# A gated cross-attention and ternary feed-forward kernel: one quarter of the first scores behind the next transposes, the tanh of the gates and the tanh coefficient in earlier places

## The chip, the cores and the metric

The kernel runs on the 8 cores of one Trainium2 chip. Every core runs the same program on its own 4 of the 32 sequences, and no core waits for another. The metric is the device time in microseconds of the slowest core. Each core has TensorE (PE, with its weight loads PEld), VectorE (DVE), ScalarE (ACT), GpSimd (POOL) and SyncE (SP), each working through its own instructions in the order in which they are written; they meet at semaphores. A change in the order of one engine's instructions therefore is a change in what stands behind what.

## The reference, cut to what matters

```python
x = x + tanh(g_xattn) * xattn(layernorm(x), ctx, mask)      # 32 x 100 x 512, ctx 32 x 361 x 512
x = x + tanh(g_ffn) * ffn(layernorm(x), w1, w3, w2)

def xattn(h, c, mask):
    scores = h @ c.T / sqrt(512)            # masked to -1e30
    return softmax(scores) @ c              # zero where a sequence has no valid key
def ffn(x, w1, w3, w2):                     # hidden 1365, weights rounded to -1, 0, 1 times mean|w|
    return (silu(x @ w1q.T) * (x @ w3q.T)) @ w2q.T
```

## The kernel before, in words

A core has four sequences k = 0 to 3. For each, VectorE takes mean and variance of x k (`stats1`) and subtracts the mean (`center1`, line 533, into xh); TensorE transposes the result in four pieces of 128 columns (`x1T`, line 622), ScalarE copies the four out of PSUM (line 432, into xT1), and TensorE multiplies with the loaded, transposed context (`scores`, line 660): four float32 matmuls of 361 columns, one for each 128 of the 512 features, each of which the trace shows as two, so 8 in a row of the profile. They accumulate on top of the mask. VectorE takes the row maximum (`max`, lines 536 and 539), ScalarE the exponential (`exp`, line 446), TensorE transposes the probabilities (`PT`), ScalarE copies them out, and TensorE multiplies with the context (`readout`, line 646). `gate` (GpSimd, line 373) is the tanh of the first gate where a sequence has a valid key; `alpha` (VectorE, lines 543 and 546) is that gate over the softmax sum, and `res` (line 553) adds readout times alpha to x. A second normalisation (`stats2`, `norm2`) and transposition (`x2T`, with the float16 parts `x2hi` by ScalarE, line 437, and `x2lo` by VectorE, line 570) follow.

The feed-forward weights are loaded in pieces, their absolute sums taken by ScalarE and VectorE (`sum`, lines 412 and 518), added over the partitions by TensorE (`total`), and `mean` makes the scale. `round` (ScalarE, line 421) writes integers into a ring, and `clip` (VectorE, line 524) limits them to -1, 0 and 1. `half` (lines 505 and 507) makes from the mean of w1 the factor c_tanh, which the first tanh of the feed-forward (line 462) needs. The first multiplication, h1 (line 729), comes for chunks 0 to 2 in two parts: `up1_early` for sequences 0 to 2, and the rest when `x2lo` of sequence 3 is there. From then on TensorE multiplies to the end: h1, h3 and the last product (line 752).

The order on each engine is written out by hand as tables of steps: `PE_STEPS`, `DVE_STEPS`, `ACT_STEPS`, `POOL_STEPS`, and `LOAD_STEPS` for the one load queue that SP issues. A step waits for its inputs and then issues; what stands behind it in its table waits too. The load queue brings, in this order, x 0, the transposed context 0, x 1, context 1, x 2, the plain context 0 and so on, and after all of them w1 in five pieces (line 305). The first piece of w1 holds chunks 0 to 4, 1280 KB; VectorE's first two sums read it, and they stand ahead of `res` 2 in its table.

TensorE opens with 25 small matmuls on constants (line 609) and has 14 more (`fill`) ahead of the first scores.

Of the kernel before, what the change touches and what calls it, by code (L numbers as in the profile page):

```python
# [31 lines left out]
    ("w1", 0), ("w1", 1), ("w1", 2), ("w1", 3), ("w1", 4), ("w3", 0), ("w3", 1), ("w3", 2), ("w3", 3),  # L32
]
PE_STEPS = [
    ("mask", 0), ("mask", 1), ("x1T", 0), ("fill", 14), ("scores_lo", 0), ("scores_hi", 0), ("x1T", 1), ("scores", 1),
    ("PT", 0), ("mask", 2), ("x1T", 2), ("readout", 0), ("PT", 1), ("mask", 3), ("scores", 2), ("readout", 1), ("cTT", 0),
    ("x1T", 3), ("cTT", 1), ("x2T", 0), ("cTT", 2), ("cTT", 3), ("PT", 2), ("scores", 3), ("readout", 2),
    ("PT", 3), ("x2T", 1), ("last_readout", 0), ("last_readout", 1), ("last_readout", 2), ("x2T", 2),
# [4 lines left out]
    ("stats1", 0), ("center1", 0), ("stats1", 1), ("center1", 1), ("max", 0), ("stats1", 2), ("center1", 2), ("alpha", 0),  # L43
    ("max", 1), ("stats1", 3), ("center1", 3), ("res", 0), ("blocks", 0), ("max", 2), ("stats2", 0), ("norm2", 0), ("alpha", 1), ("res", 1),
    ("stats2", 1), ("blocks", 1), ("norm2", 1), ("alpha", 2), ("x2lo", 0), ("max", 3), ("sum", 2), ("sum", 0), ("res", 2), ("stats2", 2),
    ("x2lo", 1), ("alpha", 3), ("norm2", 2), ("sum", 7), ("res", 3), ("mean", 0), ("x2lo", 2), ("clip", 0), ("half", 0),
    ("stats2", 3), ("clip", 1), ("norm2", 3), ("clip", 2), ("x2lo", 3), ("clip", 3), ("sum", 8),
]
ACT_STEPS = [
    ("x1T", 0), ("x1T", 1), ("exp", 0), ("PT", 0), ("tanh", 0), ("exp", 1), ("x1T", 2), ("PT", 1), ("exp", 2), ("cTT", 0),  # L50
    ("x1T", 3), ("cTT", 1), ("cTT", 2), ("cTT", 3), ("x2T", 0), ("PT", 2), ("exp", 3), ("sum", 1), ("PT", 3),
    ("x2T", 1), ("sum", 3), ("sum", 5), ("sum", 4), ("sum", 6), ("x2T", 2), ("round", 0), ("round", 1),
    ("round", 2), ("x2T", 3), ("round", 3),
# [34 lines left out]
def build_program(nc, BC, S, M, D, H):  # L88
    DC, MC, HC = D // P, -(-M // P), -(-H // P)
# [28 lines left out]
    mask = nc.dram_tensor("mask", [1, BC * M], U8, kind="ExternalInput").ap()  # L118
# [17 lines left out]
    def sb(name, shape, dt=FP32):  # L136
        return es.enter_context(nc.sbuf_tensor(name, shape, dt))
# [36 lines left out]
    x2lo = sb("x2lo", [P, DC, NT], FP16)  # L174
# [15 lines left out]
    alpha = [sb(f"alpha{k}", [S, 1]) for k in range(BC)]  # L190
# [3 lines left out]
    mean = sb("mean", [P, 3])  # L194
    inv = sb("inv", [P, 3])
    half = sb("half", [P, 3])
# [54 lines left out]
    def t_bank(name, k):  # L251
        pos = T_STEPS.index((name, k))
        return Tb_wide[pos % len(Tb_wide)] if pos < WIDE_UNTIL else Tb[pos % len(Tb)]

    def t_before(name, k):

        pos, own = T_STEPS.index((name, k)), t_bank(name, k)
        earlier = [step for step in T_STEPS[:pos] if t_bank(*step) is own]
        return earlier[-1] if earlier else None

    def t_released(name, k):

        return {"x1T": xT1_ready, "PT": probT_ready, "x2T": x2lo_ready, "cTT": cTT_ready}[name], k + 1
# [35 lines left out]
    with es, nc.Block() as block:  # L299
# [307 lines left out]
        def _(pe):  # L607
            def warm_up(bank_=Rb):
                pe.matmul(bank_[:, 0:2 * P], shares[:, :].bitcast(FP16)[:, 0:P], shares[:, :].bitcast(FP16),  # L609
                          start=True, stop=True)  # L610
# [6 lines left out]
            def transposes(name, k, tiles, ready, value):  # L617
                if t_before(name, k):
                    pe.wait_ge(*t_released(*t_before(name, k)))
                pe.wait_ge(ready, value)  # L620
                for j, tile in enumerate(tiles):
                    last = pe.transpose(t_bank(name, k)[:, j * S:(j + 1) * S], tile, ident[0:S, 0:S])  # L622
                last.then_inc(t_ready, 1)

            def total(n):

                first, end = sums_of(n)
                for made, engine in ((asum_act, "act"), (asum_dve, "dve")):
                    if any(m == n and by == engine for m, _, _, by in SUMS):
                        pe.wait_ge(made, sums_by(engine, n))  # L630
                if n:
                    pe.wait_ge(tot_read, n)
                else:
                    pe.wait_ge(*attention_done(Sb))
                pe.matmul(Sb[:, 0:end - first], shares[:, :], asum[:, first:end], start=True, stop=True)\
                    .then_inc(tot_ready, 1)

            def readout(k, m):

                i = k % 2  # L640
                if m == 0:
                    pe.wait_ge(cn_loaded[k], 16)
                    pe.wait_ge(probT_ready, k + 1)
                    if k >= 2:
                        pe.wait_ge(x1_ready, k - 1)
                last = pe.matmul(readout_bank[i][0:S, :], probT[i][0:m_rows[m], m, :], cn[k][0:m_rows[m], m, :],  # L646
                                 start=m == 0, stop=m == MC - 1)
                if m == MC - 1:
                    last.then_inc(readout_ready, 1)

            def scores(k, first, end):
                i = k % 2
                if first == 0:
                    pe.wait_ge(xT1_ready, k + 1)
                for c in range(first, end):
                    if k >= LOADED_T:
                        pe.wait_ge(cTT_ready, (k - LOADED_T) * DC + c + 1)
                    elif c == 0 or c == DC // 2 and k in CT_HALVES:
                        pe.wait_ge(cT_loaded[k][1 if c else 0], 16)
                    last = pe.matmul(score_bank[i][0:S, 0:M], xT1[i][:, c, :], cT[k][:, c, :], start=False, stop=c == DC - 1)  # L660
                if end == DC:
                    last.then_inc(scores_ready, 1)

            def masked(k):

                if k == 0:
                    pe.wait_ge(ones_ready, 1)
                if k >= 2:
                    pe.wait_ge(prob_ready, k - 1)
                pe.wait_ge(bias_ready, k + 1)  # L670
                pe.matmul(score_bank[k % 2][0:S, 0:M], ones_row[0:1, 0:S], bias[0:1, k * M:(k + 1) * M], start=True, stop=False)

            def step(name, k):
                i = k % 2
                if name == "x1T":
                    transposes(name, k, [xh[k][:, c * P:(c + 1) * P] for c in range(DC)], xh1_ready, k + 1)
                elif name == "fill":
                    for _ in range(k):
                        warm_up()
                elif name == "late_fill":  # L680
                    for _ in range(k):
                        warm_up(Ub[0])
                elif name == "mask":
                    masked(k)
                elif name == "scores":
                    scores(k, 0, DC)
                elif name == "scores_lo":
                    scores(k, 0, DC // 2)
                elif name == "scores_hi":
                    scores(k, DC // 2, DC)  # L690
                elif name == "cTT":

                    b, d = LOADED_T + k // DC, k % DC
                    if t_before(name, k):
                        pe.wait_ge(*t_released(*t_before(name, k)))
                    pe.wait_ge(cn_loaded[b], 16)
                    for m in range(MC):
                        last = pe.transpose(t_bank(name, k)[:, m * P:m * P + m_rows[m]], cn[b][0:m_rows[m], m, d * P:(d + 1) * P],
                                            ident[0:m_rows[m], 0:m_rows[m]])
                    last.then_inc(t_ready, 1)  # L700
                elif name == "PT":
                    transposes(name, k, [prob[i][:, m * P:(m + 1) * P] for m in range(MC)], prob_ready, k + 1)
                elif name == "readout":
                    for m in range(MC):
                        readout(k, m)
                elif name == "last_readout":
                    readout(BC - 1, k)
                elif name == "x2T":
                    transposes(name, k, [xh[k][:, c * P:(c + 1) * P] for c in range(DC)], xh2_ready, k + 1)
                elif name == "total":  # L710
                    total(k)
                elif name == "up1_early":
                    up(0, k, 0, (BC - 1) * S)
# [21 lines left out]
            for name, k in PE_STEPS:  # L735
                step(name, k)
# [79 lines left out]
```

## Time and profile before

| | us |
|---|---|
| median of 2 runs | 89.5 |
| lowest and highest run | 88.89 and 90.1 |
| the profiled execution's own time | 89.04 |
| its span on the slowest core, core 6 | 87.0 |
| its spans on all cores | 86.3 to 87.0 |

The span is from the first to the last instruction of a core. The rest of the profiled execution's time, about 2 us, lies around it.

```profile
PE 80.1 (92%) x480; PEld 48.7 (56%) x480; DVE 56.4 (65%) x124; ACT 47.0 (54%) x82; POOL 22.8 (26%) x43
PE   5997969999999999768999999999999999999980
DMA  1989999999999999998999616665300000001322
```

The first line gives each engine's busy time, its share of the span and its number of instructions. The other two cut the span into 40 slices of 2.2 us; a digit is the busy share in tenths. TensorE is nearly always busy, and the load engines are full for the first half.

### The profile page before, as it was taken

How to read it: one execution, taken by the hardware profiler on the slowest of the kernel's cores; microseconds unless marked ns; L12 is line 12 of the kernel's file. 1: busy time of each engine (PE TensorE's matmuls, PEld its weight loads, DVE VectorE, ACT ScalarE, POOL GpSimd, SP SyncE). 2: the span in 40 equal slices, each digit the busy share in tenths (PEclk: the TensorE clock that was granted, in tenths of full speed). 3: DMA queues.
4: the chain of work that ended last, by engine and by line, in shares of the span. 5: the costliest groups of instructions: out<-in, count | busy, mean ns of one | idle time of the engine just before them, and what ended most of it. 6: DMA issues, size and time to landing. Idle time of an engine off the chain costs nothing.

```text
span 87.0 us, 1397 instructions; the slowest of 8 cores (86.3 to 87.0 us)
## 1 busy us (share of the span) xinstructions
PE 80.1 (92%) x480; PEld 48.7 (56%) x480; DVE 56.4 (65%) x124; ACT 47.0 (54%) x82; POOL 22.8 (26%) x43
## 2 busy tenths in 40 slices
PE   5997969999999999768999999999999999999980
PEld 3775445545396443536755566555655666665670
DVE  0340637592789699985699989999599744502350
ACT  2310050350366399691899999994958599200000
POOL 5981244300172102002000000000789625600000
PEclk9999999999999999999999999999999999999999
DMA  1989999999999999998999616665300000001322
GB/s 11 215 212 265 308 305 280 345 308 333 385 337 308 298 302 356 335 307 263 365 350 356 243 31 101 100 93 65 10 0 8 0 0 0 0 8 69 119 94 94
DMA packets 12712, 16.48 MB, mean 189 GB/s; under 512 B 9057, under 2 KB 9954, under 8 KB 12066
## 3 DMA queue, kind: packets, MB, share of 16 engines
q1 hardware_dynamic: 12560, 16.40, 62.7%
q8 instruction: 4, 0.07, 0.3%
q10 hardware_dynamic: 146, 0.00, 0.1%
q14 instruction: 2, 0.02, 0.0%
HBM read 14.76 MB, written 0.82 MB: 179 GB/s over the span
## 4 chain that ended last, share of the span: by engine, by line
PE 52%; DMA 26%; SPq 8%; DVE 7%; issue 3%; ACT 1%
PE Ub L729 29%; DMA w_region<-w 26%; PE Ub L752 13%; PE Rb L729 5%; PE Sb L752 4%; SPq L315 3%; SPq L309 3%; DVE x2lo L570 2%; DVE x_rows L553 2%; DVE asum L518 2%; SPq L312 1%; DVE bn L478 1%; ACT x2hi L437 1%; PE Ub L622 0%; DVE x_in L603 0%
## 5 line engine op out<-in xcount | busy, mean ns | idle before, releaser
L729 PE MATMUL Ub<-x2hi,wq 128*128 128x400 f16 (+3 forms) x88 | 25.5, 310 | 1.3 <-DVE x2lo L570 1.0
L729 PE MATMUL Ub<-x2lo,wq 128*128 128x400 f16 (+3 forms) x88 | 25.6, 310 | 0.0
L393 POOL TENSOR_TENSOR w_region<-gf,w_region 128x400 f16<-128x400 f32 (+1 forms) x11 | 10.4, 973 | 25.1 <-ACT w_region L469 25.1
L729 PEld LDWEIGHTS Ub<-x2hi,wq 128*128 128x128 f16 (+1 forms) x88 | 8.8, 101 | 6.6 <-DVE x2lo L570 1.6
L752 PE MATMUL Ub<-w_region,w_raw 128*128 128x400 f16 (+5 forms) x88 | 12.2, 291 | 0.0
L729 PEld LDWEIGHTS Ub<-x2lo,wq 128*128 128x128 f16 (+1 forms) x88 | 8.7, 100 | 4.4
L752 PEld LDWEIGHTS Ub<-w_region,w_raw 128*128 128x128 f16 (+1 forms) x88 | 8.2, 98 | 4.4
L478 DVE BATCH_NORM_STATS2 bn<-x_in 100x6 f32<-100x512 f32 x4 | 2.8, 692 | 8.7 <-DMA x_in<-x 8.7
L469 ACT ACTIVATE w_region<-gf 128x400 f16<-128x400 f32 (+1 forms) x11 | 5.5, 530 | 2.9 <-DVE gf L595 2.9
L609 PE MATMUL Rb<-shares 128*128 128x256 f16 x39 | 6.0, 323 | 1.0 <-POOL shares L345 1.0
L377 POOL TENSOR_TENSOR rs<-mv,power 100x1 f32<-100x1 f32 x4 | 2.2, 559 | 16.6 <-DVE mv L482 16.6
L432 ACT ACTIVATE xT<-Ub 128x400 f32<-128x400 f32 x4 | 2.0, 499 | 7.9 <-PE Ub L622 7.9
L421 ACT ACTIVATE q_ring<-w_region,inv 128x512 int16<-128x512 f32 (+3 forms) x6 | 6.1, 1050 | 0.2 <-DVE inv L499 0.2
L524 DVE TENSOR_SCALAR wq<-q_ring 128x1536 f16<-128x1536 int16 (+3 forms) x10 | 4.8, 478 | 2.2 <-ACT q_ring L421 2.1
L660 PE MATMUL Ub<-ctx_t_region,xT 128*100 128x361 f32 x16 | 5.2, 469 | 0.8 <-DMA ctx_t_region<-ctx_t 0.8
L462 ACT ACTIVATE th<-Ub,c_tanh 128x400 f32<-128x400 f32 (+1 forms) x10 | 5.7, 608 | 0.3 <-PE Ub L729 0.3
L421 ACT ACTIVATE q_ring<-ctx_t_region,inv 128x1536 int16<-128x1536 f32 (+1 forms) x4 | 5.7, 1457 | 0.2 <-DVE inv L499 0.2
L421 ACT ACTIVATE q_ring<-w_raw,inv 128x1536 int16<-128x1536 f32 (+1 forms) x4 | 5.8, 1453 | 0.0
L660 PE MATMUL Sb<-ctx_t_region,xT 128*100 128x361 f32 x16 | 5.3, 474 | 0.5 <-DMA ctx_t_region<-ctx_t 0.5
L646 PE MATMUL Rb<-ctx_n_region,probT 128*100 128x512 f32 (+1 forms) x12 | 5.5, 596 | 0.2 <-issue 0.2
L609 PEld LDWEIGHTS Rb<-shares 128*128 128x128 f16 x39 | 4.4, 116 | 2.1 <-POOL shares L345 1.0
L646 PE MATMUL Ub<-ctx_n_region,probT 128*100 128x512 f32 (+1 forms) x12 | 5.5, 596 | 0.0
(86 smaller groups left out, 130.4 us busy)
## 6 DMA issues: line engine op xcount, KB each, us to landing
ctx_n_region<-ctx_n SPq DMA_DIRECT2D x4, 768.0 KB, 16.0
ctx_t_region<-ctx_t SPq DMA_DIRECT2D x3, 722.0 KB, 9.9
w_raw<-w SPq DMA_DIRECT2D x2, 1024.0 KB, 24.9
ctx_t_region<-w SPq DMA_DIRECT2D x2, 1024.0 KB, 18.6
w_region<-w SPq DMA_DIRECT2D x1, 1280.0 KB, 22.5
x_in<-x SPq DMA_DIRECT2D x4, 224.0 KB, 8.9
w_region<-w SPq DMA_DIRECT2D x1, 768.0 KB, 23.5
resT<-x_blocks SPq DMA_DIRECT2D x12, 64.0 KB, 2.2
```

Of the source, the lines that this page charges most:

```text
L309: sp.dma_start(x_in[0:SR, k * D:(k + 1) * D], x[k]).then_inc(x_loaded[k], 16)
L393: pool.tensor_tensor(glo[own, c, :], gf[c % HRING][own, :], ghi[own, c, :], ALU.subtract).then_inc(glo_ready, 1)
L421: act.activation(q_ring[:, i % QRING, 0:at_col(n, b) - a * CW], w_raw[n][:, a * CW:at_col(n, b)], ACT.Identity, scale=inv[:, n:n + 1]).the ...
L462: act.activation(th[c % HRING][own, :], Ub[c % NU][own, 0:NT], ACT.Tanh, scale=c_tanh[own, :]).then_inc(th_ready, 1)
L469: act.activation(ghi[own, c, :], gf[c % HRING][own, :], ACT.Copy).then_inc(ghi_ready, 1)
L478: dve.bn_stats(bn[k][:, :], src).then_inc(bn_chain, 1)
L524: dve.tensor_scalar(wq[n][:, a * CW:at_col(n, b)], q_ring[:, i % QRING, 0:at_col(n, b) - a * CW], 1.0, -1.0, ALU.min, ALU.max).then_inc(wq ...
L609: pe.matmul(bank_[:, 0:2 * P], shares[:, :].bitcast(FP16)[:, 0:P], shares[:, :].bitcast(FP16), start=True, stop=True)
L646: last = pe.matmul(readout_bank[i][0:S, :], probT[i][0:m_rows[m], m, :], cn[k][0:m_rows[m], m, :], start=m == 0, stop=m == MC - 1)
L660: last = pe.matmul(score_bank[i][0:S, 0:M], xT1[i][:, c, :], cT[k][:, c, :], start=False, stop=c == DC - 1)
L729: last = pe.matmul(Ub[pos % NU][0:cols, first:end], wq[n][:, at:at + cols], part[:, d, first:end], start=d == 0 and part is x2hi, stop=d = ...
L752: last = pe.matmul(Yb[i][:, 0:end - first], wq[2][own, at:at + P], part[own, c, first:end], start=c == 0 and part is ghi, stop=c == HC - 1 ...
```

## The change

Three tables get another order, and the step for the first scores is cut elsewhere.

- On TensorE the scores of sequence 0 were two halves that followed each other. Now they are three quarters, then the transposes of x 1, then the last quarter.
- On VectorE `half` 0 stood behind `clip` 0 and now stands ahead of it.
- On ScalarE the tanh of the two gates stood behind the copy of the transposed probabilities 0 and now stands ahead of the first exponential.

```diff
 PE_STEPS = [
-    ("mask", 0), ("mask", 1), ("x1T", 0), ("fill", 14), ("scores_lo", 0), ("scores_hi", 0), ("x1T", 1), ("scores", 1),
+    ("mask", 0), ("mask", 1), ("x1T", 0), ("fill", 14), ("scores_3", 0), ("x1T", 1), ("scores_4", 0), ("scores", 1),
...
-    ("x2lo", 1), ("alpha", 3), ("norm2", 2), ("sum", 7), ("res", 3), ("mean", 0), ("x2lo", 2), ("clip", 0), ("half", 0),
+    ("x2lo", 1), ("alpha", 3), ("norm2", 2), ("sum", 7), ("res", 3), ("mean", 0), ("x2lo", 2), ("half", 0), ("clip", 0),
...
 ACT_STEPS = [
-    ("x1T", 0), ("x1T", 1), ("exp", 0), ("PT", 0), ("tanh", 0), ("exp", 1), ("x1T", 2), ("PT", 1), ("exp", 2), ("cTT", 0),
+    ("x1T", 0), ("x1T", 1), ("tanh", 0), ("exp", 0), ("PT", 0), ("exp", 1), ("x1T", 2), ("PT", 1), ("exp", 2), ("cTT", 0),
...
-                elif name == "scores_lo":
-                    scores(k, 0, DC // 2)
-                elif name == "scores_hi":
-                    scores(k, DC // 2, DC)
+                elif name == "scores_3":
+                    scores(k, 0, DC - 1)
+                elif name == "scores_4":
+                    scores(k, DC - 1, DC)
```

TensorE at the first scores, before. Sb is the PSUM bank of scores 0; the transposes of x 1 read xh and write Ub.

```order
L609 MATMUL Rb<-shares 128x256 x14
L660 MATMUL Sb<-ctx_t_region,xT_0 100x361 x4
L622 MATMUL Ub<-ident,xh 128x100 x4
L660 MATMUL Ub<-ctx_t_region,xT_1 100x361 x4
L622 MATMUL Ub<-ident,prob 128x100 x3
```

And with the change:

```order
L609 MATMUL Rb<-shares 128x256 x14
L660 MATMUL Sb<-ctx_t_region,xT_0 100x361 x3
L622 MATMUL Ub<-ident,xh 128x100 x4
L660 MATMUL Sb<-ctx_t_region,xT_0 100x361
L660 MATMUL Ub<-ctx_t_region,xT_1 100x361 x4
L622 MATMUL Ub<-ident,prob 128x100 x3
```

One matmul of the four has moved behind the transposes; nothing else on the engine has.

VectorE at the first clip, between the last instructions of `x2lo` 2 and `stats2` 3, as a difference:

```order
 L499 RECIPROCAL inv<-mean 128x1
 L570 SCALAR_TENSOR_TENSOR x2lo<-Ub,x2hi 128x4x100
-L524 TENSOR_SCALAR wq<-q_ring 128x512
 L505 TENSOR_SCALAR half<-mean 128x1
 L507 TENSOR_SCALAR c_tanh<-half 128x1
+L524 TENSOR_SCALAR wq<-q_ring 128x512
 L478 BN_STATS bn_3<-x_rows 100x6
```

The clip has moved behind the two small instructions, which need only the mean.

ScalarE at the first exponential, as a difference:

```order
 L432 ACTIVATE xT_0<-Ub 128x400
 L432 ACTIVATE xT_1<-Ub 128x400
+L430 ACTIVATE tgates<-gates_sb 128x2
 L446 ACTIVATE prob,rsum<-Sb,nmax,rs_0 100x361
 L434 ACTIVATE probT<-Ub 128x300
-L430 ACTIVATE tgates<-gates_sb 128x2
```

The tanh has moved ahead of an exponential and a copy. GpSimd and SP issue what they issued before, in the same order.

## Rows read from the trace of the kernel before

**Rows 1.** Spans of the cores and their mean granted TensorE clock.

```profile
core 0: 86.8 us, clock 1.000
...
core 5: 86.6 us, clock 1.000
core 6: 87.0 us, clock 1.000
```

**Rows 2.** Chain of work that ended last, core 6: start, us, what.

```profile
8.13 22.50 DMA w_region<-w
...
39.55 1.18 PE Ub L729 x8
...
42.34 5.29 PE Ub L729 x48
```

**Rows 3.** The same chain on core 0.

```profile
1.00 5.51 PE Rb L609 x25
...
7.56 1.53 PE Rb L609 x14
9.09 2.43 PE Sb L660 x8
...
12.46 2.68 PE Ub L660 x8
...
29.16 2.59 PE Ub L646 x6
31.86 0.76 DVE x_rows L553
```

**Rows 4.** Timeline of TensorE, core 6: start, us, instructions, [idle before, releaser].

```profile
8.25 2.65 PE L660 MATMUL Sb<-ctx_t_region,xT 128*100 128x361 f32 x8 [0.52 <-DMA ctx_t_region<-ctx_t]
10.82 0.56 PE L622 MATMUL Ub<-ident,xh 100*128 100x100 f32 x4
12.18 2.65 PE L660 MATMUL Ub<-ctx_t_region,xT 128*100 128x361 f32 x8 [0.80 <-DMA ctx_t_region<-ctx_t]
```

**Rows 5.** Timeline of VectorE, core 6, at 10 to 13 us.

```profile
10.28 0.48 DVE L533 TENSOR_SCALAR xh<-x_in,mv 100x512 f32<-100x512 f32 x1
...
13.01 0.69 DVE L478 BATCH_NORM_STATS2 bn<-x_in 100x6 f32<-100x512 f32 x1 [1.29 <-DMA x_in<-x]
```

**Rows 6.** Timeline of VectorE, core 0.

```profile
8.98 0.49 DVE L533 TENSOR_SCALAR xh<-x_in,mv 100x512 f32<-100x512 f32 x1
```

**Rows 7.** Timelines of VectorE and TensorE, core 5, at the transposes of x 1.

```profile
10.56 0.49 DVE L533 TENSOR_SCALAR xh<-x_in,mv 100x512 f32<-100x512 f32 x1
...
11.19 0.51 PE L622 MATMUL Ub<-ident,xh 100*128 100x100 f32 x4
```

**Rows 8.** Core 2: issue of w1, and KB and us from issue to landing.

```profile
8.17 4.32 SPq L305 DMA_DIRECT2D w_region<-w  x5
...
w_region<-w SPq DMA_DIRECT2D x1, 1280.0 KB, 21.0
```

**Rows 9.** Timeline of VectorE, core 2, at the first two sums.

```profile
30.03 1.80 DVE L518 TENSOR_REDUCE asum<-w_region 128x1 f32<-128x512 f32 x2
```

**Rows 10.** Timeline of VectorE, core 6, at the first clip.

```profile
37.70 0.29 DVE L524 TENSOR_SCALAR wq<-q_ring 128x512 f16<-128x512 int16 x1 [0.32 <-ACT q_ring L421]
37.91 0.14 DVE L505 TENSOR_SCALAR half<-mean 128x1 f32<-128x1 f32 x1
...
38.16 0.68 DVE L478 BATCH_NORM_STATS2 bn<-x_rows 100x6 f32<-100x512 f32 x1
...
39.16 0.28 DVE L524 TENSOR_SCALAR wq<-q_ring 128x512 f16<-128x512 int16 x1
```

**Rows 11.** Core 6: timelines of ScalarE and GpSimd at the tanh and the first gate; the gates' load (KB, us to landing).

```profile
15.44 0.20 ACT L430 ACTIVATE tgates<-gates_sb 128x2 f32<-128x2 f32 x1
...
15.73 0.30 POOL L373 TENSOR_SCALAR gate<-smax,tgates 100x1 f32<-100x1 f32 x1 [0.37 <-ACT tgates L430]
...
gates_sb<-gates ACTq DMA_DIRECT2D x1, 1.0 KB, 7.0
```

## The prediction

> **What bounds the kernel now.** I read the spans of the cores first. They lie close together, from 86.3 to 87.0 us, with the granted clock at 1.000 everywhere [rows 1]. So the time is that of whichever core happens to be last, and an edit pays only by what it does for that one. Core 6 is last, with 0.2 us over core 0.
>
> Then the chain of waits, on two cores. On core 6 it goes through the load queue: the first piece of w1 is issued at 8.13 us and lands 22.50 later, at 30.63, and from there VectorE and TensorE run to a point at 42.34 behind which TensorE multiplies without a break that matters [rows 2]. On core 0 the chain has no transfer in it. It is TensorE from the first instruction: opening matmuls, scores 0 at 9.09, scores 1 at 12.46, the readout at 29.16, and then VectorE's `res` 2 at 31.86 [rows 3]. The reader is to see two different bounds of the same stage: loaded weights on one core, TensorE's own row of work on the other. Seven of the eight cores read like core 0. Up to the start of the feed-forward TensorE's work follows itself so closely on these that a delay or a gain at 12 us arrives at 30 us in full.
>
> **The transposes inside scores 0.** The transposes of x 1 stood behind all 8 records of scores 0. They also need xh 1. Scores 1 needs their copy, which ends in a gap of TensorE. With a quarter of scores 0 moved behind them, they can begin a quarter earlier: 2.43 / 4 = 0.61 us [rows 3], if xh 1 is there.
> - Core 0: xh 1 ends at 8.98 + 0.49 = 9.47 [rows 6], long before. The whole 0.61 is won. The moved quarter lies beside ScalarE's copy: on core 0 scores 1 starts 12.46 - (9.09 + 2.43) = 0.94 behind scores 0 [rows 3], for the four transposes and the copy. The transposes' record is 0.56 long, pipelined [rows 4], and 0.56 + 0.61 = 1.17 would overrun by 0.23 if nothing overlapped. Each record of a group overlaps the next, so I take no overrun; as a bound the gain is 0.38 to 0.61.
> - Core 5: xh 1 ends at 10.56 + 0.49 = 11.05 and the transposes started at 11.19 [rows 7]. On core 6 0.06 lie between the two [rows 4, 5], so 11.19 - 11.11 = 0.08 is won, the least of the cores like core 0.
> - Core 6: xh 1 ends at 10.76 and the transposes began at 10.82 already [rows 4, 5]. Nothing is won there, and scores 1 waits for its own context, which ended an idle time of 0.80 [rows 4]. The quarter of 0.61 goes into that idle time.
>
> What is later is scores 0 itself, by up to 1.0 us on core 6: transposes from 10.82, the quarter behind them, done at about 11.9 instead of 10.9. Behind it in VectorE's table stand `max` 0 and then `stats1` 2. That row starts at 13.01 after 1.29 of idle for x 2 [rows 5], so `max` 0 was done at 11.72 and may be 1.29 late at no cost. The first exponential is late by the same 1.0, but the transposes of its result stand behind scores 1, which lasts to 12.18 + 2.65 = 14.83 [rows 4]. Cost: nothing.
>
> Does the 0.61 of core 0 live? The next thing that could hold it is w1, since two sums stand ahead of `res` 2. The tightest of the cores that win the whole 0.61 is core 2: the piece lands at 8.17 + 21.0 = 29.2 [rows 8] and the sums start at 30.03 [rows 9], 0.8 us to spare. So it lives there. On core 6 the piece lands at 30.63 and nothing ahead of it counts.
>
> **The tanh ahead of the exponential.** It costs ScalarE 0.20 us [rows 11], beside its wait for the maximum, hence nothing; the gates have landed 7.0 us after their issue, which is ScalarE's second instruction [rows 11], long before 11 us. It gives `gate` 0 back the 0.37 us for which GpSimd stood idle [rows 11]; then `alpha` 0, `max` 1 and the second exponential come 0.37 sooner. But TensorE takes that result only behind readout 0, to which it came without waiting on any core. Worth nothing in the sum. It is a margin that the earlier TensorE of the other cores uses up in part.
>
> **The coefficient ahead of the first clip.** VectorE stood idle for 0.32 us before `clip` 0, waiting for the rounding, and then did `half` and c_tanh between 37.91 and 38.16, ahead of `stats2` 3 [rows 10]. Now these 38.16 - 37.91 = 0.25 us lie in the idle 0.32. `clip` 0 stays at 37.70, `stats2` 3 starts at 37.91. Behind it everything is on the path, on every core: `clip` 1 at 39.16 [rows 10] releases the matmul at 39.55, behind which stand the transposes of x2 3, their copy and `x2lo` 3, which releases the point at 42.34 [rows 2]. The clip's end at 39.44 and TensorE's start at 39.55 say that the clip ends that wait. TensorE itself is free only 0.28 earlier, which just leaves room for 0.25. Gain 0.25, with 0.28 as its ceiling and 0 as its floor should the pair push the clip back.
> The rows show a VectorE instruction starting 0.08 before the one ahead of it ends: `half` at 37.91 against the clip's end at 37.99 [rows 10]. The Trainium skill (VectorE: DVE Perf Modes, section "The DRAIN you can't avoid") states that the next op does not start until the pipe is empty. By that rule `clip` 0 would be at about 37.71 and `stats2` 3 at 38.00, a gain of 0.16 and a sum of 88.9. I go by the rows.
>
> **The sum**, against the profiled execution's 89.04 us. Core 6: 0 + 0 - 0.25, a span of 86.7. Core 0: 86.8 - 0.61 - 0.25 = 85.9. Core 5: 86.6 - 0.08 - 0.25 = 86.3. The slowest is still core 6: 89.04 - 0.25 = 88.8. The median of the runs is 89.5, 0.46 above the profiled one, with 88.89 and 90.1 as its two members; scatter between executions is larger than the term.
>
> **The rivals.**
> - *No late weights.* What speaks for it: only on core 6 does a load stand in the chain; core 2 has the same piece at 29.2 [rows 8]. In an execution where no core is that late, the last core is the one with the least gain from the transposes, 86.3 by core 5, so 0.7 less than 87.0: 88.4. Against: with eight cores loading at once one late core may be the rule. Chance 0.27.
> - *Nothing arrives.* The change does not do what it says where `clip` 0 is pushed back or the weights are late on another core too: 89.0. Chance 0.12.
> - *Slower, by the clock.* On core 6 TensorE now stands idle from about 10.2, at the end of the third quarter, to 10.82, where it had none. Were the clock to fall there, the price is in the opening matmuls: 25 in 5.51 us on core 0, against 14 in 1.53, so 0.220 each against 0.109 [rows 3], 2.8 us lost in such a stretch. Core 6 has room before w1: from scores 1 to `res` 2 core 0 takes 31.86 - 12.46 = 19.4 [rows 3], which from 12.18 gives 31.6, and the two sums end at 30.63 + 1.8 = 32.4 [rows 2, 9]. So it decides from 0.8 + 0.25 on, and the time would be 89.04 - 0.25 + 2.8 - 0.8 = 90.8, over the kernel before. Against: idle of 0.52 and 0.80 stood at this very place at a clock of 1.000 [rows 1, 4], and the idle time in total does not grow. Chance 0.05.
> The Trainium skill (TensorE: Matmul & The Clock Gate, section "Part 4: PE-mode transpose") says that transposes do not count as busy for the clock; by that rule the stretch is thinner than it looks. The rows show the clock kept with the same transposes and more idle time at once.
>
> **How the numbers follow.** Forecast 0.53 at 88.8, the rivals 0.27, 0.12 and 0.05, 0.03 for what I have not thought of. Runs of the kernel before lie from 0.15 below to 1.06 above the profiled one. From 88.8 - 0.15, and 88.4 - 0.2 for the first rival, to 88.8 + 1.06: 88.2 to 89.9. About 2% is what a measurement of this kernel can tell from no change, 1.8 us. No case but the clock comes near it and even that reads 1.75: slower by over 2% 0.03, faster by over 2% 0.03, for two favourable executions against an unfavourable median before, and 0.94 within.
>
> **What would show it.** Transposes of x 1 starting three quarters into scores 0 on core 0's kind, with scores 1 about 0.6 earlier; on a core with late x 1 an idle time before them instead. VectorE: `half` directly behind `x2lo` 2, `clip` 0 still ended by the rounding, `stats2` 3 0.2 us behind it. The distance from `x2lo` 2 to the first full-width matmul shorter by 0.25 on every core. The prediction is wrong if that distance is unchanged, if scores 1 starts behind the moved quarter and not behind the copy, or if opening-like slow matmuls stand after 10.8 us.

## The result, and the profile after

| | us |
|---|---|
| after, median of 43 runs | 88.74 (88.31 to 89.85) |
| before, median of 42 runs | 88.94 (88.68 to 90.2) |
| ratio | 0.9964, 95% interval 0.9948 to 0.9981 |

The change makes the kernel faster by 0.3 us, give or take 0.15: inside the 2% that count as no change, and outside zero. Ratios here and below leave out executions in which one die of the chip ran at a lower clock or the time was over 1.5% above the fastest, the profiled one (89.85 us, the longest of all, clock 1.000 on all cores) among them, so that a median need not follow its ratio to the last digit. Nothing below rests on the time of that execution; what it shows on core 6 is shown again by others further down. Its spans:

```profile
core 0: 86.0 us, clock 1.000
core 1: 85.5 us, clock 1.000
core 2: 85.9 us, clock 1.000
core 3: 85.0 us, clock 1.000
core 4: 85.6 us, clock 1.000
core 5: 86.4 us, clock 1.000
core 6: 87.8 us, clock 1.000
core 7: 85.6 us, clock 1.000
```

Six cores are under 86.1, where before none of the eight was under 86.3, and the last one is later than core 6 was [rows 1]. Over all executions whose cores were recorded the same shows. Below, "mean core" is the mean span over all cores and the executions compared, "last core" the median over those executions of their longest span. Before, the mean core had 86.42 us and the last core 86.9 (31 executions, beside the first experiments); after, the mean core has 86.01 and the last one 86.7 (43). So 0.4 was taken from a core on average, and 0.2 from the last.

**The transposes.** TensorE's timeline on core 0 of the kernel before, start, us, instructions:

```profile
8.93 2.60 PE L660 MATMUL Sb<-ctx_t_region,xT 128*100 128x361 f32 x8
11.37 0.51 PE L622 MATMUL Ub<-ident,xh 100*128 100x100 f32 x4
12.46 2.68 PE L660 MATMUL Ub<-ctx_t_region,xT 128*100 128x361 f32 x8 [0.59 <-ACT xT L432]
```

And on core 2 with the change:

```profile
8.94 1.99 PE L660 MATMUL Sb<-ctx_t_region,xT 128*100 128x361 f32 x6
10.76 0.56 PE L622 MATMUL Ub<-ident,xh 100*128 100x100 f32 x4
11.16 0.77 PE L660 MATMUL Sb<-ctx_t_region,xT 128*100 128x361 f32 x2
11.92 2.68 PE L660 MATMUL Ub<-ctx_t_region,xT 128*100 128x361 f32 x8
```

The transposes start 1.82 behind scores 0, where before it was 2.44; scores 1 starts 1.16 behind them. From scores 0 to scores 1 that is 2.98 instead of 3.53; on cores 1, 4 and 7, whose x 1 was a little earlier, it is 2.92 or 2.93. That is the gain of 0.6. On core 6 the same rows read:

```profile
9.09 2.04 PE L660 MATMUL Sb<-ctx_t_region,xT 128*100 128x361 f32 x6 [0.71 <-DMA ctx_t_region<-ctx_t]
12.62 0.56 PE L622 MATMUL Ub<-ident,xh 100*128 100x100 f32 x4 [1.49 <-DVE xh L533]
13.02 0.77 PE L660 MATMUL Sb<-ctx_t_region,xT 128*100 128x361 f32 x2
13.78 2.68 PE L660 MATMUL Ub<-ctx_t_region,xT 128*100 128x361 f32 x8
```

TensorE stands idle for 1.49 us, with the quarter behind it that could have filled 0.6 of them. The chain of waits of this core says for what:

```profile
1.65 9.27 DMA x_in<-x
10.94 0.70 DVE bn L478
...
12.08 0.50 DVE xh L533
12.62 0.56 PE Ub L622 x4
```

x 1 landed at 10.92, on the other cores between 7.75 and 9.06. Of w1 this chain has nothing. In the kernel before, core 6 was held by w1 instead [rows 2]. On core 5 scores 1 waits for its own context, which before it did on core 6 alone:

```profile
12.36 2.65 PE L660 MATMUL Ub<-ctx_t_region,xT 128*100 128x361 f32 x8 [0.56 <-DMA ctx_t_region<-ctx_t]
```

There it starts 4.10 behind scores 0, later than the 3.53 of the kernel before. On core 4 there is a wait that stood on no core of the kernel before, ahead of the first readout:

```profile
15.10 2.82 PE L646 MATMUL Ub<-ctx_n_region,probT 128*100 128x512 f32 x6 [0.29 <-DMA ctx_n_region<-ctx_n]
```

There the plain context 0 landed at 15.05, and the readout starts 4.01 behind scores 1 instead of 3.55.

**The coefficient.** VectorE on core 6, the lines that answer to [rows 10]:

```profile
37.82 0.55 DVE L570 SCALAR_TENSOR_TENSOR x2lo<-Ub,x2hi 128x400 f16<-128x400 f32 x1
38.29 0.14 DVE L505 TENSOR_SCALAR half<-mean 128x1 f32<-128x1 f32 x1
38.47 0.15 DVE L507 TENSOR_SCALAR c_tanh<-half 128x1 f32<-128x1 f32 x1
38.69 0.29 DVE L524 TENSOR_SCALAR wq<-q_ring 128x512 f16<-128x512 int16 x1
38.90 0.69 DVE L478 BATCH_NORM_STATS2 bn<-x_rows 100x6 f32<-100x512 f32 x1
...
39.91 0.28 DVE L524 TENSOR_SCALAR wq<-q_ring 128x512 f16<-128x512 int16 x1
```

The idle time before the clip is filled, and `stats2` 3 comes 0.21 behind `clip` 0, where it came 0.46 behind it. The chain ends this stage with

```profile
42.46 0.58 DVE x2lo L570
43.09 5.29 PE Ub L729 x48
```

which answers to the 42.34 of [rows 2]. (The prediction calls this point the first full-width matmul; the matmuls that begin there are still the narrow ones of sequence 3, and the full width follows 1.07 later.) Before, `x2lo` 2 was

```profile
36.82 0.56 DVE L570 SCALAR_TENSOR_TENSOR x2lo<-Ub,x2hi 128x400 f16<-128x400 f32 x1
```

From `x2lo` 2 to that point there are 43.09 - 37.82 = 5.27 us, before 42.34 - 36.82 = 5.52. The same 5.52 and 5.27, to 0.01, stand on all eight cores of either kernel. The clip is not pushed back: it starts 0.87 behind `x2lo` 2, before 0.88.

**The tanh.** ScalarE on core 1:

```profile
11.36 0.20 ACT L430 ACTIVATE tgates<-gates_sb 128x2 f32<-128x2 f32 x1
12.39 0.65 ACT L446 ACTIVATE prob<-Sb,nmax,rs 100x361 f32<-100x361 f32 x1 [0.83 <-DVE nmax L539]
...
16.02 0.65 ACT L446 ACTIVATE prob<-Ub,nmax,rs 100x361 f32<-100x361 f32 x1 [1.10 <-DVE nmax L539]
```

It lies ahead of a wait of 0.83. The second exponential starts 4.50 behind scores 1 (16.02 - 11.52), before 4.89; over the eight cores it is 4.19 to 5.23, the longest on core 4 with its late readout. The readout that needs its result starts 9.31 or 9.32 behind scores 1 in both where no load holds the first readout (cores 1, 2 and 6 of the changed kernel).

### The profile page after: what moved, and what is told of

The parts are those of the page before. It is cut to its first block, busy times and chain, and to the rows that moved or that the text cites. A ratio compares the mean times of both kernels' runs of the same rounds, so it can differ in the third digit from the quotient of the medians.

```text
span 87.8 us, 1397 instructions; the slowest of 8 cores (85.0 to 87.8 us)
## 1 busy us (share of the span) xinstructions
PE 80.8 (92%) x480; PEld 48.9 (56%) x480; DVE 56.3 (64%) x124; ACT 46.9 (53%) x82; POOL 22.6 (26%) x43
## 4 chain that ended last, share of the span: by engine, by line
PE 74%; DMA 11%; DVE 8%; issue 2%; SPq 1%; ACT 1%; DVEq 0%
PE Ub L729 29%; PE Ub L752 13%; DMA x_in<-x 11%; PE Ub L646 6%; PE Ub L660 6%; PE Rb L729 5%; PE Sb L752 4%; PE Sb L660 4%; PE Ub L622 3%; PE Rb L646 3%; DVE x2lo L570 2%; DVE x_rows L553 2%; DVE bn L478 2%; PE Ub L698 1%; ACT x2hi L437 1%
## 5 line engine op out<-in xcount | busy, mean ns | idle before, releaser
L609 PE MATMUL Rb<-shares 128*128 128x256 f16 x39 | 6.6, 346 | 1.0 <-POOL shares L345 1.0
L622 PE MATMUL Ub<-ident,xh 100*128 100x100 f32 x32 | 4.2, 255 | 1.5 <-DVE xh L533 1.5
```

## The experiments

Each comes with its ratio to the kernel before, measured on the same chip. The theory at the start: the coefficient is worth 0.25 us on every core, the transposes up to 0.6 on the cores with early loads and nothing on the last one, the tanh nothing.

### One part at a time

`e1_half` has the coefficient ahead of the clip and nothing else.

```diff
-    ... ("mean", 0), ("x2lo", 2), ("clip", 0), ("half", 0),
+    ... ("mean", 0), ("x2lo", 2), ("half", 0), ("clip", 0),
```

> The kernel before with only the tanh coefficient ahead of the first clip. Theory A (the coefficient's 0.25 us were on the path of every core): the time from the start of x2lo of sequence 2 to the first full-width matmul is 5.27 instead of 5.52 on every core, and the time falls by 0.25 us, ratio 0.997. Theory B (the clip is pushed back or something else holds the same point): that distance stays at 5.5 and the ratio is 1.000.

`e2_transposes` has the transposes inside scores 0 alone (the first hunk and the last of the change's diff).

> The kernel before with only the transposes of x 1 inside scores 0. Theory A (the slowest core is one whose loads are late, which gains nothing from them): scores 1 starts 0.5 us earlier on cores with early x 1 and the time falls by no more than 0.1 us, ratio 0.999 to 1.000. Theory B (TensorE's own row of work bounds the slowest core): the time falls by 0.3 to 0.5 us, ratio 0.994 to 0.997. Theory C (the moved quarter outlasts ScalarE's copy by 0.06 us, and where x 1 is late nothing pays for it): ratio 1.000 to 1.001.

`e3_tanh` has the tanh ahead of the first exponential alone.

> The kernel before with only the tanh of the gates ahead of the first exponential. Theory A (the gate was never waited for on the path): the second exponential comes 0.4 to 1 us earlier, scores 2 do not, and the ratio is 1.000. Theory B (the copy of the transposed x 2, which stands behind that exponential, bounds scores 2 on some core): ratio 0.997 to 0.999.

`e4_all` is the changed kernel again, on the chip of these three.

> The changed kernel again, beside its parts on the same chip. If the parts add up, its gain is the sum of those of the three kernels of this call: by theory A of each 0.25 to 0.35 us, ratio 0.996 to 0.997; if they replace each other it is no more than the largest of them.

| | median us | ratio | 95% interval | mean core | last core, median |
|---|---|---|---|---|---|
| before | 88.93 | | | 86.42 | 86.9 |
| `e1_half` | 88.66 | 0.9972 | 0.9949 to 0.9995 | 86.22 | 86.6 |
| `e2_transposes` | 89.03 | 1.0009 | 0.9987 to 1.003 | 86.25 | 87.0 |
| `e3_tanh` | 88.93 | 0.9999 | 0.9968 to 1.0031 | 86.41 | 86.9 |
| `e4_all` | 88.96 | 1.0004 | 0.9976 to 1.0033 | 86.00 | 86.9 |

The coefficient brings 88.93 x 0.0028 = 0.25 in the time, 0.20 on the mean core and 0.3 on the last. The distance from `x2lo` 2 to the point behind it says the same: 5.27 on all eight cores of `e1_half`, 5.52 on those of `e2_transposes` and `e3_tanh`, to 0.01. Core 6 of `e1_half`:

```profile
36.34 0.56 DVE L570 SCALAR_TENSOR_TENSOR x2lo<-Ub,x2hi 128x400 f16<-128x400 f32 x1
41.60 0.22 PE L729 MATMUL Ub<-x2hi,wq 128*128 128x100 f16 x1 [0.18 <-DVE x2lo L570]
```

The transposes bring 0.17 to the mean core and nothing to the last one; theory B, TensorE's own row of work, fell. The ratio alone would leave room for theory C, a cost where x 1 is late. The traces do not: from the landing of x 1 to scores 1 there are 13.78 - 10.92 = 2.86 us on core 6 of the changed kernel, and 12.29 - 9.43 = 2.86 on core 6 of `e1_half`, where no quarter stands between. The tanh brings nothing: the second exponential comes 3.54 to 4.38 behind scores 1 instead of 4.89, the readout of its result 9.31 or 9.32 behind as before.

`e4_all` missed what was expected of it, 0.996 to 0.997. Its mean core is where the 43 runs have it, but the time is 0.2 above them, with intervals that barely overlap, and 0.3 above `e1_half`, which has only a part of the change. In 9 of its 11 executions the last core is over 0.7 us behind the middle ones, in 16 of the 43. So it drew late cores more often than the others; whether by chance is not shown. Its mean core, 0.42 below the kernel before, is about the sum of the parts (0.20 and 0.17); its time is not. The last core of its profiled execution (86.9 us), TensorE:

```profile
8.48 2.04 PE L660 MATMUL Sb<-ctx_t_region,xT 128*100 128x361 f32 x6 [0.41 <-DMA ctx_t_region<-ctx_t]
11.79 0.56 PE L622 MATMUL Ub<-ident,xh 100*128 100x100 f32 x4 [1.27 <-DVE xh L533]
```

and that of `e2_transposes` (core 3, 86.6 us):

```profile
8.41 2.04 PE L660 MATMUL Sb<-ctx_t_region,xT 128*100 128x361 f32 x6 [0.62 <-DMA ctx_t_region<-ctx_t]
11.24 0.56 PE L622 MATMUL Ub<-ident,xh 100*128 100x100 f32 x4 [0.79 <-DVE xh L533]
```

It is the same picture as core 6 above, on another core each time: the last core is one on which x 1 was late, here at 10.09 and 9.55. In `e3_tanh`, with the old order on TensorE, it was so too: x 1 landed at 10.28 on its last core, core 6.

### The tanh inside the whole change

```diff
-    ("x1T", 0), ("x1T", 1), ("tanh", 0), ("exp", 0), ("PT", 0), ("exp", 1), ...
+    ("x1T", 0), ("x1T", 1), ("exp", 0), ("PT", 0), ("tanh", 0), ("exp", 1), ...
```

> The changed kernel with the tanh of the gates back behind the transposes of the probabilities, its place in the kernel before; the other two parts stay. Theory that the tanh is worth nothing: the readout of sequence 0 starts 3.55 us behind scores 1 on cores whose context 0 is there, as with the tanh moved, and the ratio to the kernel before is that of the changed kernel, 0.996 within 0.003. Rival, that the earlier TensorE uses up the margin that the tanh gives: the distance from scores 1 to the second sequence's readout grows by 0.1 to 0.4 us on the cores whose scores 1 starts first, and the ratio is 0.999 or more. In the kernel before the second exponential started at 17.36 on core 0, in the changed one at 16.35.

Measured: 88.69 us, ratio 0.998 (0.9952 to 1.0009), mean core 85.93. The second exponential starts 4.89 behind scores 1 again, the second readout 9.32 behind it as ever (4.86 and 9.29 on core 7). The margin is used up nowhere: without the tanh's move the transposes of the second probabilities still had time. The ratio's interval alone would leave room for the rival; the unchanged distances do not.

### Where the quarter goes

`e6_halves` puts x 1's transposes in the middle of scores 0: two halves around them.

```diff
-                    scores(k, 0, DC - 1)
+                    scores(k, 0, DC // 2)
...
-                    scores(k, DC - 1, DC)
+                    scores(k, DC // 2, DC)
```

> The changed kernel with the scores of sequence 0 cut in two halves instead of three quarters and one, the transposes of x 1 between them. Theory A (the quarter fills the gap of ScalarE's copy to 0.1 us, a half outlasts it): on cores with early x 1 scores 1 start 1.6 behind the transposes and not 1.10, which takes back all of the earlier start, and on cores with late x 1 scores 1 come 0.5 us later: ratio 0.998 to 1.002. Theory B (the scores take up no time that counts): ratio 0.996.

Measured: 89.24 us, ratio 0.9997 (0.9959 to 1.0035). TensorE on its last core, core 6:

```profile
8.84 1.43 PE L660 MATMUL Sb<-ctx_t_region,xT 128*100 128x361 f32 x4
11.38 0.56 PE L622 MATMUL Ub<-ident,xh 100*128 100x100 f32 x4 [1.11 <-DVE xh L533]
11.78 1.38 PE L660 MATMUL Sb<-ctx_t_region,xT 128*100 128x361 f32 x4
12.99 2.59 PE L660 MATMUL Ub<-ctx_t_region,xT 128*100 128x361 f32 x8
```

Scores 1 starts 1.62 behind the transposes on all eight cores, against 1.10 to 1.16 with the quarter. The half outlasts the copy by 0.5 and holds scores 1; the quarter does not. Of that, 0.1 comes back at the readout (3.46 behind scores 1 instead of 3.55). Where x 1 is late the half costs 0.5, where it is early the transposes come 0.5 sooner than with the quarter and nothing is won. The interval of the ratio holds what either theory expected; it is the distances that decide for A.

### x 1 ahead of the first context

If late x 1 is the trouble, load it first. `e5_x1_first`:

```diff
-    ("x", 0), ("cT", 0), ("x", 1), ("cT", 1), ...
+    ("x", 0), ("x", 1), ("cT", 0), ("cT", 1), ...
...
-    ... ("fill", 14), ("scores_3", 0), ("x1T", 1), ("scores_4", 0), ("scores", 1),
+    ... ("fill", 14), ("x1T", 1), ("scores", 0), ("scores", 1),
```

> The changed kernel with x 1 loaded ahead of the transposed context 0, and the transposes of x 1 whole, ahead of scores 0. Theory A (the slowest core is one whose x 1 lands late, and the change could do nothing for it): x 1 lands by 6 us, scores 1 wait for their context or follow scores 0 directly, and the time falls by another 0.3 to 0.5 us against the changed kernel, ratio to the kernel before 0.991 to 0.994. Theory B (it is late loading in general, whichever tensor): context 0 lands 0.7 later instead and the ratio stays at 0.996 to 0.998. Theory C (four more transposes ahead of scores 0 put them 0.4 later on the cores without late loads): those cores come to 86.3 and the ratio is 0.996.

`e9_x1_first_fill8` also cuts the fillers, ("fill", 4), ("x1T", 1), ("fill", 4).

> As the one before it, with 8 of the 14 fill matmuls, four on either side of the transposes of x 1. Theory A (on cores whose loads are early the fill, which ends at 8.9 to 9.1, holds scores 0): scores 0 start 0.5 us earlier there and no later elsewhere, those cores come to 85.7 and the ratio is 0.989 to 0.993. Theory B (the slowest core waits for loads, not for the fill): as the one before, within 0.1 us. Theory C (less work ahead of the wait lets the clock fall): scores 0 take over 3.5 us instead of 2.4 and the ratio is over 1.01.

Measured: 89.31 us, ratio 1.0018 (0.9986 to 1.0051), and 90.06 us, 1.01 (1.0051 to 1.0149). x 1 now lands at 4.2 to 5.4 us, context 0 at 8.8 to 9.4 in `e5_x1_first` and 9.0 to 9.9 in `e9_x1_first_fill8`, instead of 7.0 to 9.0: scores 0 starts 0.13 to 0.23 behind it on every core. The lateness is not gone, it stands at the other tensor, and behind that at w1. VectorE on core 3 of `e5_x1_first`, the last one with 87.8 us:

```profile
30.96 1.81 DVE L518 TENSOR_REDUCE asum<-w_region 128x1 f32<-128x512 f32 x2 [0.54 <-DMA w_region<-w]
32.69 0.74 DVE L553 SCALAR_TENSOR_TENSOR x_rows<-Ub,alpha,x_in 100x512 f32<-100x512 f32 x1
```

And on core 4 of `e9_x1_first_fill8`, the last one with 87.9 us:

```profile
30.87 1.81 DVE L518 TENSOR_REDUCE asum<-w_region 128x1 f32<-128x512 f32 x2 [0.68 <-DMA w_region<-w]
```

Theory A of either run fell, and theory B's 0.996 to 0.998 was too good. Why fewer fillers cost another 0.7 us in the second (five executions compared) is not shown; the clock did not do it at scores 0, which took 2.65 us there (core 4) as on core 6 of the kernel before [rows 4].

### The plain context 0

The after profile shows a readout waiting for context 0. In `e7_cn0_early` the last third of the plain context 0 is loaded behind all other contexts, so that what the first readout needs lands sooner. It leaves out part of the attention of sequence 0, whose readout uses the first block of the context in place of the last.

```diff
+                    end = (MC - 1) * D if k == 0 else MC * D
...
-                last = pe.matmul(..., cn[k][0:m_rows[m], m, :],
+                last = pe.matmul(..., cn[k][0:m_rows[m], 0 if k == 0 else m, :],
```

> The changed kernel with one third of the plain context 0 loaded at the end of the contexts, and the readout of sequence 0 taking the first third for the last (so the attention of sequence 0 is not the reference's). Theory A (readout 0 waits for that load on some cores, but on others than the slowest): the distance from scores 1 to readout 0 is 3.55 on every core, where the changed kernel had up to 4.01, and the ratio is that of the changed kernel, 0.996 to 0.997. Theory B (that load is what took the transposes' gain on the slowest core): ratio 0.992 to 0.994.

Measured: 88.78 us, ratio 0.9974 (0.9942 to 1.0006), the last core's median 86.7 as in the changed kernel. The readout stands 3.54 to 3.55 behind scores 1 on all eight cores, so the wait is gone, and the time is where it was. The wait costs single cores up to 0.5 us; by itself it does not make the last core.

### No wait for x 1 at all

Up to here two theories explain that the last core gains nothing from the transposes. Theory A: it is a core with late x 1. Theory B: the whole loading keeps TensorE on a short lead, and when one transfer no longer holds it, the next does. `e10_x0_for_x1` takes sequence 1's first layernorm from x 0's data, in the changed kernel, and `e11_before_x0_for_x1` in the kernel before. Both leave out sequence 1's own scores.

```diff
-                    dve.wait_ge(x_loaded[k], 16)
-                    stats(k, rows(k), bn1, mv1, stats1, float(D))
+                    dve.wait_ge(x_loaded[0 if k == 1 else k], 16)
+                    stats(k, rows(0 if k == 1 else k), bn1, mv1, stats1, float(D))
```

> The changed kernel, but the first layernorm of sequence 1 takes its statistics and its centred rows from x 0's data, so that nothing waits for x 1 before the residual of sequence 1; what this leaves out is sequence 1's own attention scores. Theory A, that the slowest core of an execution is one whose x 1 lands late, so that the transposes' gain does not reach it: now the transposes of x 1 start three quarters into scores 0 on all eight cores, and the time is 88.1 to 88.4 us, ratio 0.991 to 0.994 to the kernel before. Theory B, that the slowest core is late with all of its loads and the next one (context 0 or 1, or w1) holds it as long: time as the changed kernel's, 88.6 to 88.8, ratio 0.996 to 0.998.

> The same edit on the kernel before, where the transposes of x 1 stand behind all of scores 0 (left out again: sequence 1's own attention scores). Theory A and B both expect little here, since on most cores x 1 was there by the end of scores 0: 88.7 to 88.9, ratio 0.997 to 1.000. What tells them apart is the distance to the run before: under A the changed order is 0.5 to 0.8 us ahead (0.25 of the coefficient and 0.3 to 0.6 of the transposes), under B 0.25.

Measured: 88.52 us, ratio 0.9959 (0.9931 to 0.9987), mean core 85.80, last core 86.5; and 88.80 us, ratio 0.999 (0.9968 to 1.0013), mean core 86.38, last core 86.7. The first fell between what A (88.1 to 88.4) and B (88.6 to 88.8) expected. The two stand 0.28 apart, where A wanted 0.5 to 0.8 and B 0.25; each of the two ratios is uncertain by 0.2 to 0.25 us, so the times lean to B and do not exclude A's lower end. The mean core did take the gain: 86.38 - 85.80 = 0.58, of which 0.33 is not the coefficient's. The last one took 0.2, the coefficient's part. TensorE on core 3, the last of the profiled execution of `e10_x0_for_x1` (86.4 us):

```profile
8.43 2.04 PE L662 MATMUL Sb<-ctx_t_region,xT 128*100 128x361 f32 x6 [0.43 <-DMA ctx_t_region<-ctx_t]
10.30 0.51 PE L624 MATMUL Ub<-ident,xh 100*128 100x100 f32 x4
...
11.72 2.65 PE L662 MATMUL Ub<-ctx_t_region,xT 128*100 128x361 f32 x8 [0.30 <-DMA ctx_t_region<-ctx_t]
...
15.91 1.53 PE L648 MATMUL Ub<-ctx_n_region,probT 128*100 128x512 f32 x3 [0.51 <-DMA ctx_n_region<-ctx_n]
```

The transposes follow three quarters of scores 0 without a wait, and then the three contexts hold TensorE in turn: 0.43 before scores 0, 0.30 before scores 1, 0.51 before the readout. Core 6 of the changed kernel says the same from the other side: its context 1 landed at 13.24, 0.54 ahead of scores 1 at 13.78, so with an early x 1 it could have won 0.4 at most (scores 1 starts 0.13 behind such a landing). By these traces theory A is too narrow; x 1 is the first of several transfers that hold a core, not the one.

### Fewer fillers

```diff
-    ... ("x1T", 0), ("fill", 14), ("scores_3", 0), ...
+    ... ("x1T", 0), ("fill", 8), ("scores_3", 0), ...
```

> The changed kernel with 8 opening filler matmuls instead of 14. Theory A: on cores whose first context is there early, scores 0 starts up to 0.6 us sooner, the slowest core, which waits for x 1, is where it was: ratio 0.996 within 0.003, with the mean of the cores' spans lower by 0.1 to 0.4 us. Rival, that the opening matmuls bound the slowest core: ratio 0.991 or less. Rival by the clock: with fewer of them TensorE starts scores 0 slow, records of 0.22 us and more per matmul behind the fillers, and the ratio is over 1.005.

Measured: 88.68 us, ratio 0.9977 (0.9953 to 1.0001), mean core 85.89. On seven of the eight cores scores 0 now starts 0.13 to 0.14 behind the landing of context 0, with an idle time before it. The last one, core 1:

```profile
9.44 2.04 PE L660 MATMUL Sb<-ctx_t_region,xT 128*100 128x361 f32 x6 [1.70 <-DMA ctx_t_region<-ctx_t]
11.75 0.56 PE L622 MATMUL Ub<-ident,xh 100*128 100x100 f32 x4 [0.27 <-DVE xh L533]
```

On this last core the loads are the bound and not the fillers. The other rival, by the clock, fell too: behind an idle time of 1.70 its three quarters of scores 0 took 2.04 us, as on core 6 of the changed kernel. Against `e8_no_tanh` on the same chip (85.93) the fillers brought the mean core next to nothing.

## Why the prediction was right, and where not

**The time.** Forecast 88.8, measured 88.74. The sum was made against the profiled 89.04; the median of the two runs shown, 89.5, was 0.6 above that of 42. From that median, 88.94, the same 0.25 gives 88.69; that the forecast lies within 0.06 of the result is closer than the scatter allows, and in so far luck. What the runs bear out is the composition: 0.25 from the coefficient, nothing on the last core from the transposes, nothing from the tanh. What came out otherwise than written is below.

**The coefficient: right in size.** 5.52 became 5.27 on every core, and `e1_half` alone has nearly the ratio of the whole change, 0.9972 against 0.9964. By the Trainium skill (VectorE: DVE Perf Modes, section "The DRAIN you can't avoid") the next operation does not start until the pipe is empty. From that the prediction worked out 0.16 and 88.9. The rows after disagree: c_tanh ends at 38.62, the clip begins at 38.69, but `stats2` 3 begins at 38.90, 0.08 ahead of the clip's end at 38.98, just as `half` began 0.08 ahead of it before [rows 10]. The same section adds that an operation that is not held starts earlier, and these rows agree with that; the prediction had weighed only the general sentence. The overlap was there to be kept, and 0.25 was won.

**The transposes: right by the kind of core.** 0.6 less from scores 0 to the transposes where x 1 is early (cores 1, 2, 3, 4 and 7), 0.1 on cores 0 and 5, an idle time instead on core 6. Which core is of which kind changed with the execution: core 0, from which the whole 0.61 was expected, waited 0.29 for its x 1. (The prediction's smallest gain, 0.08 on core 5, was not the smallest of its rows: on core 7 xh 1 ended at 10.86 and the transposes started at 10.96, which leaves 0.05. Its span of 86.3 keeps it from being the last.) No overrun of the moved quarter: 1.10 to 1.16 to scores 1, as `e3_tanh` has it with no quarter there (1.15 on its core 6), and `e6_halves` shows what an overrun looks like, 1.62.

**What holds the next: wrong.** "The next thing that could hold it is w1" was argued from core 2's 0.8 us to spare. Two loads are nearer. The transposed context 1 was weighed on core 6 only; on core 5 of the kernel before it landed at 11.67, 0.62 ahead of scores 1, and in the changed kernel's execution it held scores 1 there by 0.56. The plain context 0 is loaded ahead of w1 and read 15 us sooner. It lands at 14.0 to 15.7 on the cores of the kernel before, where the readout begins at 15.6 to 16.2, so on core 0 it had 1.97 to spare and on core 1 only 0.19. Take 0.6 off, and it holds: core 4 lost 0.46 of its gain there, cores 0, 3 and 7 about 0.1. The rows that would have told it are the landings of every load ahead of w1, on every core. The plain context 0 cost nothing in the time that `e7_cn0_early` could show.

**Who is last: the mechanism was too narrow.** The prediction had one late core, held by w1, and gave 0.27 to "no late weights", in which the last core would be of core 5's sort and the time 88.4. In none of the profiled executions with the changed order was w1 what made the last core late: it was x 1 (the change, `e2_transposes`, `e4_all`, `e6_halves`), x 1 by 0.3 to 0.6 us only (`e7_cn0_early`, `e8_no_tanh`), or the contexts (`e10_x0_for_x1`, `e12_fill8`). w1 did it only where the loads had been reordered (`e5_x1_first`, `e9_x1_first_fill8`). The rival's 88.4 exists: 7 of the 43 runs lie at or below 88.48, and the profiled ones of `e7_cn0_early` and `e8_no_tanh` had 88.24 and 88.27, with last cores of 86.2. It is the favourable end of the scatter and not a case of its own. The likeliest case came out right for the reason that late loads, whichever, do not get earlier.

**"Nothing arrives": fell** for the coefficient and held for the transposes on the last core. **The clock: fell.** TensorE stood idle for 1.49 us on core 6, and behind the transposes its scores 1 took 2.68, as core 2's did without the idle time. It is these times that speak: the granted clock reads 1.000 also over the opening matmuls, which took 0.220 each on core 0 [rows 1, 3], so the 1.000 that the prediction leant on would not have shown the fall that it priced. By the Trainium skill (TensorE: Matmul & The Clock Gate, section "Part 4: PE-mode transpose") matmuls in transpose mode do not count as busy in the same way. The two idle times and the transposes between them slowed no matmul here.

**What stays open.** How large the transposes' share of the time is: between the `e1_half` ratio of 0.9972 and the whole change's 0.9964 lie 0.07 us, less than either interval, and `e2_transposes` and `e4_all` stand slightly above the kernel before. `e10_x0_for_x1` suggests another 0.1 with x 1 out of the way, also inside its interval. And why a certain core's loads are late in a certain execution was not found: the last core was 6, 3, 0, 6, 5, 4, 3 and 1 in the executions named above.

## What to carry to other kernels

Cores that start to load at once do not finish loading at once. An edit that lets the compute start sooner pays on the cores whose data is there, and the metric is the other one; a term that stands behind the last load, small as it is, pays in full. Ask of a gain not only whether the next wait holds it, but list every load that is read between its place and the end with its slack on each core.

## What the runs showed of the hardware

- The same transfer, second or third in its queue, lands at very different times: x 1 between 7.4 and 10.9 us over the cores and executions with the load order unchanged, context 0 between 6.7 and 9.3. The load engines are busy throughout (nines in almost every slice of the DMA line ahead of the middle of the span), and what one tensor wins by going first (x 1 at 4.2 to 5.4) the next one pays (context 0 at 8.8 to 9.4 in `e5_x1_first`).
- Unlike that, everything from the transposes on repeats to 0.02 us where no load holds it: 19.39 from scores 1 to `res` 2, 4.65 from there to `x2lo` 2, 5.27 in the changed kernel on to the point behind which TensorE multiplies to the end. So a term of 0.25 can be read off one profiled execution, though the time needs 12 runs to show it.
- Scores 1 starts 1.10 behind transposes that follow TensorE's own work and 1.16 behind transposes that waited, with a quarter of scores behind them or with none, unless context 1 lands later still (1.73 on core 5 of the changed kernel, 1.16 on core 3).
